# Transposing k by a DMA from SBUF to SBUF instead of on TensorE

## What was changed

k gets a tile of its own, laid out chunk by chunk (`k_fm`), and q keeps one (`q_fm`). The eight TensorE transposes of a chunk and the ScalarE copy out of PSUM go. In their place SyncE's queue issues one `dma_start_transpose` for each chunk, 128 x 1024 bf16 from `k_fm` to `k_tm`, and the state update waits for its landing. The last chunk of a sequence has no state update, so it gets no copy (chunk 31; chunk 15 neither).

```diff
+def k_loads(G):
+    return G // 2 + 1 - (G % 2) * ((G + 1) // 16)
...
-    qk0, h_base = at("qk0", [P, 16, 512], BF16)
+    q0, h_base = at("q0", [P, DC, 512], BF16)
+    k0, _ = at("k0", [P, 4, DC, P], BF16)
...
             def scores(G, half):
...
-                                   qk[T % 2][r0:r0 + 64, 8 + h // 2, c * P:(c + 1) * P],
-                                   qk[T % 2][r0:r0 + 64, h // 2, c * P:(c + 1) * P],
+                                   k_fm[T % 2][r0:r0 + 64, c, h // 2, :],
+                                   q_fm[T % 2][r0:r0 + 64, h // 2, c * P:(c + 1) * P],
...
             def update_state(G):
...
-                e.wait_ge(sem["ktev"], G + 1)
+                e.wait_ge(sem["kt%d" % (G % 2)], 16 * k_loads(G))
...
-            def k_transposes(G):
-                T, c = G // 4, G % 4
-                if c == 0:
-                    e.wait_ge(sem["kev"], 8 * T + 8)
-                if G > 2:
-                    e.wait_ge(sem["x1ev"], G - 2)
-                for fc in range(DC):
-                    ins = e.transpose(tr[:, fc * P:(fc + 1) * P], qk[T % 2][:, 8 + fc, c * P:(c + 1) * P], ident[:])
-                ins.then_inc(sem["kT"], 1)
...
             def x1_transposes(G):
                 e.wait_ge(sem["ln"], G + 1)
-                e.wait_ge(sem["ktev"], min(G + 3, CHUNKS))
...
                 out_projection(G)
-                if more:
-                    k_transposes(G + 1)
                 fill(G, 3)
...
             def k_evacuation(T, i):
                 e.wait_ge(sem["proj"], 24 * T + 2 * i + 1)
-                e.activation(qk[T % 2][:, 8 + i, :], ps[:, 0, :], AF.Identity, bias=cols[:, 8 + i:9 + i],
-                             scale=SCALE_K).then_inc(sem["kev"], 1)
+                if T > 1 and i == 0:
+                    e.wait_ge(sem["kt0"], 16 * k_loads(4 * T - 6))
+                    e.wait_ge(sem["kt1"], 16 * k_loads(4 * T - 5))
+                e.activation(k_fm[T % 2][:, :, i, :], ps[:, 0, :].rearrange("p (c t) -> p c t", t=P), AF.Identity,
+                             bias=cols[:, 8 + i:9 + i], scale=SCALE_K).then_inc(sem["kev"], 1)
...
-            def k_tokens(G):
-                e.wait_ge(sem["kT"], G + 1)
-                e.activation(k_tm[:, G % 2, :], tr, AF.Copy).then_inc(sem["ktev"], 1)
...
         @block.sync
...
+            def k_tokens(G):
+                T, c = G // 4, G % 4
+                if c == 0:
+                    e.wait_ge(sem["kev"], 8 * T + 8)
+                if G > 1:
+                    e.wait_ge(sem["S"], s_evacs(G - 1))
+                e.dma_start_transpose(k_tm[:, G % 2, :].rearrange("p (a n) -> p a n", n=P),
+                                      k_fm[T % 2][:, c, :, :].rearrange("p a n -> p (a n)"),
+                                      ).then_inc(sem["kt%d" % (G % 2)], 16)
...
             load_xr(1)
+            k_tokens(0)
             for G in range(CHUNKS):
+                if G + 1 < CHUNKS and (G + 1) % 16 < 15:
+                    k_tokens(G + 1)
...
             e.wait_ge(sem["xob"], CHUNKS)
+            e.wait_ge(sem["kt0"], 16 * k_loads(CHUNKS - 2))
+            e.wait_ge(sem["kt1"], 16 * k_loads(CHUNKS - 1))
             load_pair(5)
```

More of the change, by code:

```diff
@@ L32 @@
 SEMAPHORES = (
-    "const", "cols", "bias", "wo", "xf0", "xf1", "xr0", "xr1", "tm0", "tm1", "fm0", "fm1",
+    "const", "cols", "bias", "wo", "xf0", "xf1", "xr0", "xr1", "kt0", "kt1", "tm0", "tm1", "fm0", "fm1",
     "wqk0", "wqk1", "wqk2", "wqk3", "wqk4", "wqk5", "wqk6", "wqk7", "wv0", "wv1",
@@ L38 @@
     "lf0", "lf1", "lt0", "lt1", "lt2", "lt3", "out0", "out1", "out2",
-    "proj", "kev", "qev", "vev", "kscale", "sc", "mask", "y", "yev", "S", "Sev", "kT", "ktev",
+    "proj", "kev", "qev", "vev", "kscale", "sc", "mask", "y", "yev", "S", "Sev",
     "op", "xob", "res", "sq", "mean", "var", "sqrt", "rstd", "ln", "x1T", "x1ev",
@@ L116, in build_core_program @@
     v1, wd_base = at("v1", [P, 4, D], BF16)
-    qk1, _ = at("qk1", [P, 16, 512], BF16)
+    q1, _ = at("q1", [P, DC, 512], BF16)
+    k1, _ = at("k1", [P, 4, DC, P], BF16)
     at_sb, _ = at("at_sb", [P, 2, HEADS, P], BF16)
@@ L126, in build_core_program @@
     wd = put("wd_bf", [P, H3C, D], BF16, wd_base)
-    qk, v = (qk0, qk1), (v0, v1)
+    q_fm, k_fm, v = (q0, q1), (k0, k1), (v0, v1)
     x_fm, base = at("x_fm", [P, 2, DC, 512], BF16)
@@ L265, in attend @@
                                        S_sb[r0:r0 + 64, pair * 64:(pair + 1) * 64],
-                                       qk[T % 2][r0:r0 + 64, pair, c * P:(c + 1) * P],
+                                       q_fm[T % 2][r0:r0 + 64, pair, c * P:(c + 1) * P],
                                        start=False, stop=True, skip_group_check=True)
@@ L345, in _ @@
                     scores(0, 1)
-                if idx == 22:
-                    k_transposes(0)
             for G in range(CHUNKS):
@@ L382, in q_evacuation @@
                 e.wait_ge(sem["proj"], 24 * T + 2 * i + 2)
-                e.tensor_scalar(qk[T % 2][:, i, :], ps[:, 1, :], 1.0, cols[:, i:i + 1],
+                e.tensor_scalar(q_fm[T % 2][:, i, :], ps[:, 1, :], 1.0, cols[:, i:i + 1],
                                 ALU.mult, ALU.add).then_inc(sem["qev"], 1)
@@ L539, in _ @@
                 k_evacuation(0, idx // 2)
-            k_tokens(0)
             for G in range(CHUNKS):
@@ L548, in _ @@
                 fill(G, 2)
-                if G + 1 < CHUNKS:
-                    k_tokens(G + 1)
                 square(G)
```

## What the kernel has to compute

```python
qkv = x @ Wqkv_w.T + Wqkv_b                 # q, k, v: (B, H, L, 64)
k = k * scale                               # 1/8
scores = einsum('bhld,bhmd->bhlm', q, k)
y = einsum('bhlm,bhmd->bhld', scores * causal, v)
x = layernorm(x + (merge_heads(y) @ out_w.T + out_b))
g, u = x @ (w_gate/127).T, x @ (w_up/127).T
x = layernorm(x + (silu(g) * u) @ (w_down/127).T)
```

## The kernel as it stood

| what | value |
|---|---|
| time, three runs | 1602.08, 1686.95 (median), 1909.3 us |
| profiled execution: its own time, span | 1601.03 us, 1599.5 us |
| cores | 1597.0 to 1599.5 us, granted clock 0.992 to 0.994 |
| TensorE busy | 1547.2 us (97%) |
| VectorE, ScalarE, GpSimd busy | 428.9, 381.2, 175.3 us |
| chain that ended last | TensorE 95%, DMA 2%, ScalarE 1% |
| hardware DMA queue, software DMA queue | 15.2%, 15.3% of 16 engines' span |

### Profiler output for the unedited kernel

One profiled execution on the slowest core, in us unless ns is written; L12 is line 12 of the kernel. 1 busy time (PEld: TensorE's weight loads), 2 busy tenths in 40 slices (PEclk: granted clock), 3 DMA queues, 4 the chain that ended last, 5 costly groups with the idle time before them and its releaser, 6 DMA issues.

```text
span 1599.5 us, 23462 instructions; the slowest of 8 cores (1597.0 to 1599.5 us)
## 1 busy us (share of the span) xinstructions
PE 1547.2 (97%) x9154; PEld 726.4 (45%) x9154; DVE 428.9 (27%) x801; ACT 381.2 (24%) x581; POOL 175.3 (11%) x158
## 2 busy tenths in 40 slices
PE   1899999999999999999999999999999999999997
PEld 0345545544545444444444444444444444444443
DVE  0244344443444443212112212212112112211211
ACT  0132333233233244112112113112112112112111
POOL 2112222222122111000000000000000000001001
PEclk8899999999999999999999999999999999999999
DMA  9857876765321271711011012002002002002001
GB/s 162 140 98 161 142 136 150 132 141 119 81 67 67 80 250 41 243 60 46 1 47 60 1 40 66 1 36 70 0 21 86 0 17 90 1 7 73 0 1 53
DMA packets 38875, 119.49 MB, mean 75 GB/s; under 512 B 3824, under 2 KB 3824, under 8 KB 37744
## 3 DMA queue, kind: packets, MB, share of 16 engines
q0 software_dynamic: 9776, 36.18, 15.3%
q1 hardware_dynamic: 28992, 81.81, 15.2%
HBM read 120.59 MB, written 48.23 MB: 106 GB/s over the span
## 4 chain that ended last, share of the span: by engine, by line
PE 95%; DMA 2%; ACT 1%; issue 0%; POOL 0%; DVE 0%; POOLq 0%; DVEq 0%; ACTq 0%
PE ps L334 21%; PE ps L207 20%; PE ps L221 20%; PE ps L174 14%; PE ps L185 7%; PE ps L293 7%; DMA ob_bc<-ob 2%; PE ps L243 1%; PE ps L257 1%; PE ps L264 1%; PE ps L304 1%; PE ps L313 1%; PE ps L282 1%; ACT L511 0%; ACT L529 0%
## 5 line engine op out<-in xcount | busy, mean ns | idle before, releaser
L207 PE MATMUL ps<-x_fm,wgu 128*128 128x512 bf16 x1536 | 362.9, 379 | 4.0 <-ACT silu_s L511 4.0
L221 PE MATMUL ps<-x_fm,wgu 128*128 128x512 bf16 x1536 | 362.9, 379 | 0.0
L334 PE MATMUL ps<-wd_bf,h_fm 128*128 128x512 bf16 x1536 | 332.8, 379 | 0.0
L174 PE MATMUL ps<-x_fm,wqk_bf 128*128 128x512 bf16 x1024 | 240.9, 383 | 39.7 <-DVE qk L383 20.2
L396 DVE TENSOR_TENSOR h_fm<-silu_s,ps 128x512 bf16<-128x512 bf16 x192 | 132.1, 688 | 506.4 <-PE ps L221 465.8
L207 PEld LDWEIGHTS ps<-x_fm,wgu 128*128 128x128 bf16 x1536 | 149.5, 98 | 183.8 <-issue 5.2
L334 PEld LDWEIGHTS ps<-wd_bf,h_fm 128*128 128x128 bf16 x1536 | 150.3, 98 | 181.2
L221 PEld LDWEIGHTS ps<-x_fm,wgu 128*128 128x128 bf16 x1536 | 149.9, 98 | 179.8
L511 ACT ACTIVATE silu_s<-ps 128x512 bf16<-128x512 f32 x192 | 114.8, 598 | 467.1 <-PE ps L207 466.9
L174 PEld LDWEIGHTS ps<-x_fm,wqk_bf 128*128 128x128 bf16 x1024 | 94.1, 98 | 145.2 <-issue 44.5
L524 ACT ACTIVATE sqs<-h1f 128x1024 bf16<-128x1024 f32 x64 | 67.7, 1058 | 301.2 <-DVE h1f L432 296.6
(11 more groups left out here) (53 smaller groups left out, 557.4 us busy)
## 6 DMA issues: line engine op xcount, KB each, us to landing
xr<-x SPq DMA_DIRECT2D x32, 512.0 KB, 4.3
out<-h1f SPq DMA_DIRECT2D x32, 512.0 KB, 2.6
x_fm<-xT POOLq DMA_DIRECT2D x8, 1024.0 KB, 11.4
x1t_scr<-x_tm SPq DMA_DIRECT2D x32, 256.0 KB, 2.3
x1f_scr<-x1f SPq DMA_DIRECT2D x32, 256.0 KB, 3.6
wgu_scr<-wgu POOLq DMA_DIRECT2D x16, 512.0 KB, 9.7
x_fm<-x1f_scr SPq DMA_DIRECT2D x8, 1024.0 KB, 6.9
wgu<-wgu_scr SPq DMA_DIRECT2D x4, 2048.0 KB, 14.7
```

Source lines behind the costliest of these rows:

```text
L174: ins = e.matmul(ps[:, b, :], wqk[:, oc // 2, kc, (oc % 2) * P:(oc % 2 + 1) * P], x_fm[:, T % 2, kc, :], start=(kc == 0), stop=(kc == DC - 1))
L207: ins = e.matmul(ps[:, b, :], pairs[hc // 4][:, 0, kc, (hc % 4) * P:(hc % 4 + 1) * P], x1_fm[:, f % 2, :, kc, :], start=(kc == 0), stop=(k ...
L221: ins = e.matmul(ps[:, b, :], pairs[hc // 4][:, 1, kc, (hc % 4) * P:(hc % 4 + 1) * P], x1_fm[:, f % 2, :, kc, :], start=(kc == 0), stop=(k ...
L334: ins = e.matmul(ps[:, b + n2, :], h_fm[:, hc, cc * P:(cc + 1) * P], wd[:, hc, n2 * 512:(n2 + 1) * 512], start=(hc == 0), stop=(hc == H3C ...
```

## Forecast, written ahead of the run

The prediction took TensorE to bound the kernel, busy for all 270 us from 130 to 400 us. 1601 - 19.5 (transposes of k) = 1581.5, plus 2 us for late copies, gave a forecast of 1584 us, between 1578 and 1650.

## Measured

Faster: a run takes 0.56% less time than it did.

The changed kernel takes 1590.39 us (median of 11 runs, 1587.79 to 1602.15); the kernel before, beside it, 1601.73 us. The ratio is 0.9944, with a 95% interval of 0.9923 to 0.9964: faster by about 11 us (0.6%), less than the 17 us of the forecast.

A forecast was written before the change was run, and what follows sets the result against it.

The forecast's parts named there:

- The step that failed: TensorE queue, attention stage: removing eight transposes of k saves 0.61 us for one chunk, 19.5 us in 32 chunks.
- The slack of the new wait: State update waiting for the transposing DMA: some 20 us from issue to the update that reads the copy.
- The rule that the prediction quoted from the Trainium skill: Transposing DMA of k: 1,309 ns for a 128x128 block, by which eight make an estimated 10.5 us.
- The 2 us for late copies: State update's wait for the copy: 2 us added to the 1581.5 us sum for single late copies.
- The strongest way to the other side: Attention-stage DMA: copies take 18.4 us against a 16.6 us chunk, kernel about 1671 us; chance of slower 0.24.

## Looking back

### Why the forecast was right in its direction and 6 us short

The main cause of the gain is the one forecast: TensorE bounds the attention stage, and the eight transposes of k left its queue. A steady chunk fell from 17.19 to 16.74 us on every core, and with every transposition done twice the kernel took 13.9 us more (1601.62 to 1615.52). So the eight are worth 0.445 us a chunk, 14.2 us in 32 chunks.

**The step that failed** is the size of that term. The prediction took "0.61 us for one chunk" from the timeline, the length of the block, and made 19.5 us of it. The shown length of a matmul block holds the whole of its last matmul, 219 ns for one with 128 columns as the profile models it, and the next block enters under it: on the core where k's block began at 507.97 us, the next began at 508.42. What a block cost this bound engine is the distance from its start to its successor's start. Here that is 0.45 us, 27% less than its length, and it accounts for 5.3 of the 6.4 us by which the forecast was too low. The Trainium skill, "TensorE: Matmul & The Clock Gate", section "Wait — 56ns, not 53.3ns?", gives 55.6 ns from start to start for 128 columns at the higher clock; eight make 0.445 us, and the traces agree.

**The slack of the new wait** was judged rightly for nearly all copies. The prediction had some 20 us from the issue of a copy to the state update that reads it. The median copy landed in 5.0 us on the slowest core and the fastest in 3.0. With all but two of the copies left out, the ordinary chunk stayed at 16.74 us, so the copies cost nothing there. The rule that the prediction quoted from the Trainium skill, 1,309 ns for each 128x128 block by DMA ("VectorE: DVE Perf Modes", "The three transpose paths"), doesn't hold for this copy by simple multiplication: eight blocks in one instruction landed in 3.0 us at best and 5.0 in the median, not in an estimated 10.5.

**The 2 us for late copies** had no working behind them, and that they come close to the difference of the medians (1590.4 us with the copies, 1588.0 without, with overlapping intervals) is luck. What the traces show is no steady toll, but a chance of a long wait on one of eight cores. In the changed kernel's profile one copy of core 2 landed after 23.9 us, TensorE idled 4.63 us, the granted clock fell to 1.2 GHz for the matmuls after it, and the chunk was 7.1 us longer; in another profiled run, with an edit only from chunk 28 on, one copy landed after 32.3 us and the chunk was 15.8 us longer. The metric takes the slowest of eight cores, so it collects such events: of 14 runs with transposing copies and all weight conversions in their place, 6 had a core above 1590 us; of 10 without this pair (without copies, with plain ones, or with half the conversions in a chunk) none was above 1588.7. These 10 ran on one chip, and 3 of the 14, two of them late, on another; the chip of the other 11 is not on record. That the chip has a part in it was not tested.

**The strongest way to the other side**, copies of 18.4 us as a rule, did not come about, but its ground did: engines already 0.73 busy. The copies lifted that share, which adds up packet times, to 0.84 to 0.91 over the eight cores from 130 to 400 us. With half the weight conversions (512 KB transfers of the software queue) in a chunk it was 0.61 to 0.71, no update waited there, and the kernel took 1587.6 us. With plain copies of the same bytes it was 0.73 to 0.78, and no update waited. So it is shown that the transposing form raises the share. That this makes single copies late is likely, and not shown: one profiled run and three counted times of each variant stand behind it, and a core with the same share as the late one (1.07 against 1.06 from 200 to 260 us) had no late copy. Which of the packets ahead delays a particular copy was not traced.

**A wait that the forecast did not have**: up to 3 us on single cores between chunks 29 and 30, with or without the copies. x for chunk 30 lands late behind a burst of 7 MB of loads, in the kernel before too (14.8 to 17.4 us after its issue), but in the shorter chunks GpSimd's add of it overlaps a 128x1 VectorE operation, which takes up to 1.82 us instead of 0.22; on the two worst cores (20.66 and 20.30 us, in the kernels without copies and with plain ones) a lower granted clock comes on top, at which the next eight matmuls took 3.25 us instead of 1.89. With the burst spread over three chunks that interval was 17.63 us on all eight cores.

The sum: 1601.7 - 14.2 = 1587.5 us, against 1588.0 measured with the copies left out; the 2.4 us from there to 1590.4 go with the copies, as a difference of two medians.

### What to carry to other kernels

Price what you take from a bound engine by the distance from its start to its successor's start, not by its shown length; for the eight short matmuls here the two differed by a quarter. A transfer with ample slack in the median can still set the time of an eight-core kernel: look at its longest landing on every core and in more than one run, and at the share of the DMA engines in the stretch where it runs. When a stage gets faster, its other transfers may not (here the load of x for chunk 30), so look again at the ones that were only just in time.

### What the runs showed of the hardware

- A transposing DMA of 256 KB from SBUF to SBUF takes more packet time on the 16 engines than a plain one. On core 4 from 420 to 540 us, at the same pace of one chunk in 16.74 us, the DMA share was 0.26 without copies, 0.31 with plain ones and 0.38 with transposing ones: by this an estimated 0.8 and 2.0 us of all 16 engines for a copy. 30 copies brought 31,680 more packets, nearly all under 512 B. The Trainium skill, "Advanced Engine Details and Errata", section "X-Bar Transpose (TRN2)", has them as fast as regular ones; for the engines' time these runs do not agree. The shortest landings lie closer, 3.0 against 2.2 us.
- On SyncE's queue the issue of a transposing copy lasted about 1.3 us at the shortest and that of a plain one 0.47 us; the longest lasted 13.85 us (at 186.54 us on a core with a DMA share of 0.91 from 130 to 400 us) and 1.7 us.
- After TensorE stood idle for 4.63 us, and likewise after 13.13 us, eight 512-column matmuls took 3.59 us instead of 1.90, at a granted clock of 0.50: a late transfer was paid for a second time, with 2.4 and 2.6 us on top of the wait. After a wait of 2.44 us on another core the clock stayed at 1.00.
- A VectorE operation with two small SBUF inputs did not end before the GpSimd add beside it (1.82 us instead of 0.22). The Trainium skill, "GPSIMD Engine Reference", section "1. Specifications", has the two engines share their way to SBUF for such operations; the trace agrees with that.
